# Top-2 mixture of experts: the input through a ring of two buffers, the slot table blanked from three weight tiles

## What was changed

The input of a batch goes to `x_in`, a ring of two buffers, and no longer to one of eight places in the tile of `w2`. A load from the third batch on waits until the batch two before it is normalized. The shared weights are issued after the first batch. The blank rows are no longer one row, stored with a broadcast: VectorE zeroes 24 rows' worth per partition (6192 elements) in each of the tiles `w1`, `w3` and `w2`, GpSimd writes their ids, and three stores of 24, 24 and 23 tiles write `slots_d`. They are issued after the last input load. The expert weights are issued when these stores and that of the spare rows of `sum_d` have landed.

```diff
--- before.py
+++ after.py
@@ -823,6 +823,7 @@
     DVE_ROWS = tuple(b for b in range(NB) if b not in POOL_ROWS)
     RING = 4
     XRING = 8
+    BLANK = (TILES + 2) // 3
     slots_d = nc.dram_tensor("top2_slots", [TILES * P, W_ROW], F32, kind="Internal").ap()
     sum_d = nc.dram_tensor("top2_sum", [T + P, D], F32, kind="Internal").ap()
     with Scope(nc, "top2") as sc:
@@ -869,7 +870,7 @@
                 "t_g_ready", "t_h_ready", "hT_ps", "hT_ready", "t_y_ps", "t_y_ready", 
                 "base_st", "y_var", "y_scale", "yn_ready", "x_out_p", "x_out_v", "dch", "consts", "blank")
         z = {s: sc.sem(s) for s in sems}
-        x_ready = [sc.sem(f"x_ready{b}") for b in range(NB)]
+        x_ready = [sc.sem(f"x_ready{i}") for i in range(2)]
         y_in = [sc.sem(f"y_in{b}") for b in range(NB)]
         xr_in, x_stored = sc.sem("xr_in"), sc.sem("x_stored")
         xg_in = [sc.sem(f"xg_in{i}") for i in range(XRING)]
@@ -877,8 +878,8 @@
         wr_in, ws_in = sc.sem("wr_in"), sc.sem("ws_in")
         rows_of = lambda a: a.rearrange("(b p t) d -> b p t d", t=NT, p=P)
         rows_in = lambda a: a.rearrange("b (p t) d -> b p t d", t=NT)
-        blank = y[:, :, :].rearrange("p i d -> p (i d)")[:, 0:W_ROW]
-        x = w2[:, 0:E * JH, :].rearrange("p (b t) d -> p b t d", t=NT)
+        blanks = [(i * BLANK, min((i + 1) * BLANK, TILES), t.rearrange("p a d -> p (a d)")[:, 0:BLANK * W_ROW]
+                   .rearrange("p (i d) -> p i d", d=W_ROW)) for i, t in enumerate((w1, w3, w2))]
         total = w3.rearrange("p a d -> p (a d)")[:, 0:NB * NT * D].rearrange("p (b t d) -> p b t d", b=NB, t=NT)
         xres = w1.rearrange("p a d -> p (a d)")[:, 0:NB * NT * D].rearrange("p (b t d) -> p b t d", b=NB, t=NT)
         pR = bank[4][:, 0:TT * E].rearrange("p (t e) -> p t e", e=E)
@@ -901,17 +902,20 @@
             def _(sp):
                 sp.dma_start(wr[:, :, :], w["L3_ffn_w_router"].rearrange("(k p) e -> p k e", p=P)).then_inc(wr_in, 16)
                 for b in range(NB):
-                    sp.dma_start(x[:, b, :, :], rows_in(src)[b]).then_inc(x_ready[b], 16)
-                for t, one, k in ((w1, "L3_ffn_ws1", KD), (w3, "L3_ffn_ws3", KD), (w2, "L3_ffn_ws2", JH)):
-                    sp.dma_start(t[:, E * k:, :], w[one].rearrange("(k p) h -> p k h", p=P)).then_inc(ws_in, 16)
-                sp.wait_ge(z["blank"], 2)
-                sp.dma_start(slots_d.rearrange("(i p) d -> p i d", p=P), blank.unsqueeze(1).to_broadcast([P, TILES, W_ROW]))\
-                    .then_inc(z["spare_in"], 16)
-                sp.dma_start(sum_d[T:T + P, :], blank[:, 0:D]).then_inc(z["spare_in"], 16)
+                    if b >= 2:
+                        sp.wait_ge(z["xn_ready"], b - 1)
+                    sp.dma_start(x_in[:, b % 2, :, :], rows_in(src)[b]).then_inc(x_ready[b % 2], 16)
+                    for t, one, k in ((w1, "L3_ffn_ws1", KD), (w3, "L3_ffn_ws3", KD), (w2, "L3_ffn_ws2", JH)):
+                        if b == 0:
+                            sp.dma_start(t[:, E * k:, :], w[one].rearrange("(k p) h -> p k h", p=P)).then_inc(ws_in, 16)
+                sp.wait_ge(z["blank"], 6)
+                for first, end, t in blanks:
+                    sp.dma_start(slots_d[first * P:end * P, :].rearrange("(i p) d -> p i d", p=P), t[:, 0:end - first, :])\
+                        .then_inc(z["spare_in"], 16)
+                sp.dma_start(sum_d[T:T + P, :], blanks[0][2][:, 0, 0:D]).then_inc(z["spare_in"], 16)
+                sp.wait_ge(z["spare_in"], 16 * 4)
                 for e in range(E):
                     for t, many_w, k in ((w1, "L3_ffn_w1", KD), (w3, "L3_ffn_w3", KD), (w2, "L3_ffn_w2", JH)):
-                        if e == 0 and t is w2:
-                            sp.wait_ge(z["xn_ready"], NB)
                         sp.dma_start(t[:, e * k:(e + 1) * k, :],
                                      w[many_w][e].rearrange("(k p) h -> p k h", p=P)).then_inc(z["w_in"], 16)
                 sp.wait_ge(z["sent"], 16 * TOP * TT)
@@ -947,9 +951,9 @@
                 link = Chain(dve, z["dch"]).link
 
                 def stats(b):
-                    dve.wait_ge(x_ready[b], 16)
-                    for t in range(NT):
-                        last = nc.vector.bn_stats(stat[:, b % 2, t, :], x[:, b, t, :])
+                    dve.wait_ge(x_ready[b % 2], 16 * (b // 2 + 1))
+                    for t in range(NT):
+                        last = nc.vector.bn_stats(stat[:, b % 2, t, :], x_in[:, b % 2, t, :])
                     link(last)
                     for t in range(NT):
                         last = nc.vector.bn_aggr(mv[:, b % 2, t, :], stat[:, b % 2, t, :])
@@ -958,7 +962,7 @@
                 def scale(b):
                     dve.wait_ge(z["rstd_ready"], 2 * (b + 1))
                     for t in range(NT):
-                        last = nc.vector.tensor_scalar(xall[:, b * NT + t, 0:D], x[:, b, t, :], mv[:, b % 2, t, 0:1],
+                        last = nc.vector.tensor_scalar(xall[:, b * NT + t, 0:D], x_in[:, b % 2, t, :], mv[:, b % 2, t, 0:1],
                                                        rstd[:, b % 2, t:t + 1], ALU.subtract, ALU.mult)
                     last.then_inc(z["xn_ready"], 1)
 
@@ -967,6 +971,8 @@
                         stats(b)
                     if b >= 1:
                         scale(b - 1)
+                    if 1 <= b <= 3:
+                        nc.vector.memset(blanks[b - 1][2], 0.0).then_inc(z["blank"], 1)
 
                 def shared_product(u):
                     dve.wait_ge(z["g_ready"], u + 1)
@@ -1271,9 +1277,6 @@
                 nc.gpsimd.tensor_scalar(iota_t[:, :], iota_t[:, :], 1.0, 0.0, ALU.mult, ALU.add).then_inc(z["consts"], 1)
                 nc.gpsimd.tensor_copy(xall[:, :, D:D + 1].rearrange("p t a -> p (t a)").bitcast(U32), token[:, :])\
                     .then_inc(z["consts"], 1)
-                nc.gpsimd.memset(blank, 0.0).then_inc(z["blank"], 1)
-                pool.wait_ge(z["blank"], 1)
-                nc.gpsimd.iota(blank[:, D:D + 1].bitcast(U32), [[0, 1]], base=T, channel_multiplier=1).then_inc(z["blank"], 1)
                 for b in range(NB):
                     pool.wait_ge(z["var_ready"], b + 1)
                     nc.gpsimd.tensor_scalar(rstd[:, b % 2, :], mv[:, b % 2, :, 1], EPS, None, ALU.add)\
@@ -1281,7 +1284,13 @@
                     pool.wait_ge(z["rstd_ready"], 2 * b + 1)
                     nc.gpsimd.tensor_tensor(rstd[:, b % 2, :], rstd[:, b % 2, :], c.minus_half[:, 0:NT], ALU.pow)\
                         .then_inc(z["rstd_ready"], 1)
-                pool.wait_ge(z["spare_in"], 16 * 2)
+                    if b == 3:
+                        pool.wait_ge(z["blank"], 3)
+                        for first, end, t in blanks:
+                            ids = t[:, 0:end - first, D:D + 1].rearrange("p i a -> p (i a)").bitcast(U32)
+                            nc.gpsimd.iota(ids, [[0, end - first]], base=T, channel_multiplier=1)\
+                                .then_inc(z["blank"], 1)
+                pool.wait_ge(z["spare_in"], 16 * 4)
                 pool.wait_ge(z["xn_ready"], NB)
                 for i in range(TOP):
                     pool.wait_ge(z["slot_ready"], i + 1)
```

## What the kernel has to compute

```python
def _L3_ffn_ref(x, w_router, w1, w3, w2, ws1, ws3, ws2):
    NUM_EXPERTS, TOP_K = 8, 2           # HIDDEN = SHARED_HIDDEN = 512, D = 256
    xf = x.reshape(-1, D_MODEL)         # 4096 tokens here: x is (8, 512, 256)
    T = xf.shape[0]
    scores = jax.nn.softmax(xf @ w_router, axis=-1)
    expert_weights, expert_indices = jax.lax.top_k(scores, TOP_K)
    cw = jnp.zeros((T, NUM_EXPERTS), dtype=xf.dtype)
    cw = cw.at[jnp.arange(T)[:, None], expert_indices].add(expert_weights)
    h = jax.nn.silu(jnp.einsum('td,edh->teh', xf, w1)) * jnp.einsum('td,edh->teh', xf, w3)
    y = jnp.einsum('teh,ehd->ted', h, w2)
    moe_out = jnp.einsum('te,ted->td', cw, y)
    shared = jax.nn.silu(xf @ ws1) * (xf @ ws3) @ ws2
    out = shared / (TOP_K + 1) + moe_out * (TOP_K / (TOP_K + 1))
...
x = x + _layernorm(_L3_attn_ref(_layernorm(x), ...))
x = x + _layernorm(_L3_ffn_ref(_layernorm(x), ...))    # the stage that the diff touches
return x
```

## Where the time went without the edit

| what | value |
|---|---|
| time, median of 3 runs (lowest to highest) | 5268.96 us (5255.78 to 5280.1) |
| profiled execution: time / span | 5268.96 us / 5267.2 us |
| mean granted TensorE clock | 0.882 |
| busy share of the span: TensorE, VectorE, ScalarE, GpSimd | 78%, 47%, 38%, 39% |
| 4500 to 4590 us, TensorE's granted clock | 0.50 up to 4560, 1.00 from 4570 |
| 4590 to 4670 us, TensorE busy | 25.23 us of 80 |
| 4800 to 5210 us (the expert tiles), TensorE busy | 409.30 us of 410 |

### One profiled run, no edit

The page is one execution under the profiler, slowest core; times in us unless marked ns, Lnnn a source line. Parts: engine busy times, 40 slices in busy tenths (PEclk is TensorE's granted clock), DMA queues, the critical chain, the costliest instruction groups (busy, mean ns, idle before and its releaser), DMA issues. The chain is left out here.

```text
span 5267.2 us, 65167 instructions
## 1 busy us (share of the span) xinstructions
PE 4109.5 (78%) x23438; PEld 2844.5 (54%) x23438; DVE 2474.1 (47%) x4367; ACT 1993.8 (38%) x3621; POOL 2039.0 (39%) x2049
## 2 busy tenths in 40 slices
PE   5697789659999935955888859768887888759995
PEld 2575477336666615952444435446665666535663
DVE  5433552324444465244656612267777778301222
ACT  3212412223323311223555512267777777101222
POOL 3433033222222213652222111158888889231223
PEclk9788877879999967976999989889999999779998
DMA  4631351110000064974244310111111111721224
GB/s 121 214 99 48 84 156 27 55 61 1 17 9 13 9 204 135 297 233 115 86 112 114 86 61 32 38 35 41 45 45 45 45 41 43 240 76 32 46 46 120
DMA packets 311730, 438.12 MB, mean 83 GB/s; under 512 B 68870, under 2 KB 225862, under 8 KB 307286
## 3 DMA queue, kind: packets, MB, share of 16 engines
q1 hardware_dynamic: 288902, 403.60, 25.0%
q0 software_dynamic: 22512, 30.36, 3.1%
HBM read 303.84 MB, written 130.03 MB: 82 GB/s over the span
## 5 line engine op out<-in xcount | busy, mean ns | idle before, releaser
L3126 POOL TENSOR_TENSOR mamba_hC<-mamba_h_t,mamba_cb 128x512 f32<-128x512 f32 x512 | 686.1, 1360 | 163.0 <-DVE mamba_h_t L2674 157.3
L2674 DVE TENSOR_TENSOR_SCAN mamba_h_t<-mamba_dA,mamba_pB 128x512 f32<-128x512 f32 x512 | 606.2, 1210 | 245.3 <-ACT mamba_dA L2830 92.7
L3018 PE MATMUL mamba_pB<-ident,mamba_dBT 128*128 128x128 f32 x2048 | 339.8, 292 | 116.3 <-DVE mamba_h_t L2674 77.5
L3018 PEld LDWEIGHTS mamba_pB<-ident,mamba_dBT 128*128 128x128 f32 x2048 | 248.1, 149 | 272.2 <-DVE mamba_h_t L2674 126.2
L2830 ACT ACTIVATE mamba_dA<-mamba_delta,mamba_a_neg 128x512 f32<-128x512 f32 x512 | 356.6, 713 | 1.0 <-DVE mamba_h_t L2674 0.9
L3027 PE MATMUL mamba_pY<-ident,mamba_hC 128*128 128x128 f32 x2048 | 327.1, 285 | 7.4 <-POOL mamba_hC L3126 6.5
L1665 POOL TENSOR_SCALAR mqa_prob<-mqa_prob,mqa_rinv 128x128 f32<-128x128 f32 (+3 forms) x256 | 136.9, 535 | 484.7 <-DVE mqa_rinv L1462 484.0
L2032 DVE TENSOR_REDUCE mha_nmax<-mha_pM 128x1 f32<-128x384 f32 (+3 forms) x352 | 217.3, 638 | 226.7 <-PE mha_pM L2314 224.3
L1523 ACT ACTIVATE mqa_prob<-mqa_pS,mqa_nmax 128x128 f32<-128x128 f32 (+3 forms) x256 | 134.4, 525 | 459.7 <-DVE mqa_nmax L1456 459.6
L1302 POOL DMA_INDIRECT top_sum<-top_y,top_xg x71 | 110.3, 1554 | 445.1 <-ACT top_y L1112 434.5
L2151 ACT ACTIVATE mha_prob<-mha_pW 128x512 f32<-128x512 f32 (+1 forms) x352 | 190.6, 561 | 236.0 <-PE mha_pW L2332 234.4
(11 more groups left out here) (564 smaller groups left out, 9415.9 us busy)
## 6 DMA issues: line engine op xcount, KB each, us to landing
expert_w<-in_L_ffn_W SPq DMA_DIRECT2D x48, 1024.0 KB
delta_shared<-delta_w SPq DMA_DIRECT2D x64, 576.0 KB, 4.7
mamba_cb<-mamba_c SPq DMA_DIRECT2D x128, 256.0 KB, 3.1
mha_qkT<-mha_parts_d SPq DMA_DIRECT2D x96, 256.0 KB
delta_w<-delta_wst SPq DMA_DIRECT2D x32, 576.0 KB, 2.8
expert_w<-in_L_ffn_W SPq DMA_DIRECT2D x48, 256.0 KB
top_w<-in_L_ffn_w SPq DMA_DIRECT2D x24, 512.0 KB
top_slots<-top_y SPq DMA_DIRECT2D x1, 9159.0 KB, 43.6
```

The costliest lines, as they stand in the source:

```text
L2674: nc.vector.tensor_tensor_scan(h_t[:, n % RH, :], dA[:, n % RA, :], pB[n % 2][:, :], 0.0, ALU.mult, ALU.add).then_inc(z["scan_ready"], 1)
L3018: last = nc.tensor.transpose(pB[n % 2][:, tok(t)], dBT[:, r % RS, t, ct * P:(ct + 1) * P], c.ident[:, :])
L3126: nc.gpsimd.tensor_tensor(hC[:, n % RO, :], h_t[:, n % RH, :], cb[:, r % RC, :], ALU.mult)\
```

## A guess before measuring

The prediction took TensorE's transposes and router products in the last stage's head as the bound; VectorE's memsets and the input ring would delay it. 5268.96 + 16 = 5285 us, range 5246 to 5314.

## Measured

Change in run time: +0.58%.

The changed kernel took 5286.66 us in the median (5253.51 to 5321.34), the kernel before, timed beside it, 5259.82 us (5235.23 to 5297.42). The ratio is 1.0058 (95% interval 1.0037 to 1.0079): slower by 0.58%, which is 30.5 us on 5259.82 (19.5 to 41.6); the two medians alone lie 26.8 us apart, inside that interval. The profiled execution took 5275.74 us, its span is 5274.0 us, its granted clock 0.886.

A forecast was written before the change was run, and what follows sets the result against it.

The forecast's parts named there:

- the forecast of 16 us: Head of the last stage: it ends near 4572.6, 16 us later, and the delay passes to the end nearly whole.
- (1): Start of the last stage's head: the first normalized batch ready at about 4517.
- (2): VectorE's loop in the head: three memsets estimated at 5.3 us each, the first batches 8.3 us apart.
- (3): Input ring in the head: 3.8 us landing plus 3.0 us of work, 6.8 us where no memset hides the load.
- TensorE's head: Transposes and router products at the last stage's start, 5.0 us per batch without a break, setting the end before.
- VectorE's feed: Statistics and scaling in the head, 3.0 us per batch, well ahead of TensorE before the memsets and ring.
- (4): Finish of the head: last batches ready at 4562 and 4564, then 8.6 us of TensorE to the router's end.
- The total of 5285 us: Whole kernel: 5268.96 us before plus the 16 us delay of the last stage's head.
- The likeliest case: Whole kernel: time within 0.5% of the kernel before, chance 0.53.
- the blank store and the expert weights: Last stage: store moves to about 4555, lands within 43.6 us; weights follow, about 34 us; neither adds to the end.
- The strongest case for the other side: ScalarE's stall beside the scatters depends on moved transfers: 5252 us without its longest piece, 5235 without all; faster 0.12.
- the weight loads: Beside the scatters: weight loads now meeting them could lengthen ScalarE's stall, to about 5310 us.

## Looking back

### Why the time rose by 0.58%, and why the forecast of 16 us was too small

- **The main cause: the router's end comes later, and everything behind it on TensorE with it.** The router's products end later because VectorE hands over the normalized batches later. With the last stage run alone, the change moved the router's end from 54.1 to 80.9 us (26.8 us) and the stage's time from 767.45 to 794.54 us (27.1 us). In the full kernel's traces the router's end is 25.4 us later after the stage's first load, and the end of the span 27.7 us; the timed ratio of 1.0058 (1.0037 to 1.0079) is 30.5 us (19.5 to 41.6).
- **It has two parts of about equal size.** With the memsets left out, but the ring of two input buffers and the new place of the shared weights kept, the last stage took 782.08 us, 14.6 us more than before: a load is issued only when a buffer is free, takes 3.3 us to land, and statistics and scaling follow, so a batch comes every 6.5 us, and TensorE could take one every 5.0 us. Some 4.4 us of these 14.6 are the place of the shared weights, an estimate from the run under (1) below. With the three memsets alone it took 782.39 us, 14.9 us more: they stretch three of VectorE's turns from 3.0 to 9.4 us. The sum of 29.5 us is 2.4 us above the whole of 27.1, and by the router's end the two share 5.0 us; in the turns with a memset VectorE never waited for a load.
- **Right: which engine and chain.** The prediction had TensorE's head as what sets the end before, VectorE's feed as what would set it after, and the delay passed on nearly whole. From the router's end to the first expert tile all nine traces that have the scatters show 240.2 to 243.8 us, whichever part of the change they have.
- **Wrong: the size of the head's delay, forecast 16 us, 25.4 us in the trace.** Measured from the stage's first load, four terms were too small. (1) The loads of shared weights ahead of the second batch: the first batch was expected normalized 10.3 us after the first load and was at 13.1 (2.8 us). VectorE takes the statistics of the second batch before it scales the first, so 1.5 MB of weights in between hold up both. With the weights behind the second load the last stage alone took 788.50 us against 792.87 beside it, 4.4 us less. (2) The turns with a memset: 9.4 us instead of 8.3; the three took 28.2 us where the forecast's times had 25 (3.2 us). The memset itself was sized well (5.22 us, forecast 5.3), but VectorE is idle 1.24 us ahead of each, 3.7 us in all. (3) The three turns of the ring behind them: 20.3 us instead of 20 (0.3 us). (4) The finish: the forecast had the eighth batch ready 2 us behind the seventh and added 8.6 us of TensorE's work to it, 10.6 us from the seventh. But the seventh is the late one, and from there TensorE has 13.7 us of work; that is 3.1 us more. 16 + 2.8 + 3.2 + 0.3 + 3.1 = 25.4 us.
- **The total of 5285 us lay close to the measured 5286.66 us by luck of its base.** The base was the 5268.96 us of three runs; timed beside the changed kernel, the kernel before had a median of 5259.82 us. A base 9.1 us too high made up for most of what the delay was too small. The likeliest case was put within 0.5%, and the measured ratio's centre lies just beyond.
- **Right but for about 1 us: the blank store and the expert weights cost nothing where they went.** Measured from the stage's first load, the store was issued 48 us later than before and the weights 51 us later. The first of the weights waited for the stores until 4578.41 us, so these had landed 11 us ahead of the first scatter (4589.58 us), and the weights were there long before their use: the stretch behind the router is as long as before within the spread named above. The exception is in the head. The eighth input load is issued directly ahead of the blank store, and in all six traces with the ring VectorE waited 4.2 to 4.3 us for it, against 3.3 to 3.5 us for those from the third on that it had to wait for (5.2 us once). That load and store slow each other is likely but not shown; no run moves the store alone.
- **The strongest case for the other side fell.** It held that ScalarE's pauses beside the scatters depend on transfers that the change moves, so that 33 us or more might vanish. They stayed (24.63 and 33.01 us before, 24.63 and 37.20 us after). Nor did the weight loads lengthen the stretch behind the router beyond its spread, though the last of them was issued 5 us ahead of the first scatter before and 22 us behind it after. The pauses hang on the scatters: with the 64 scatters left out the last stage of before took 713.57 us (one execution, on another chip) in place of 767.45 us, and no such pause was left. Why ScalarE waits there is open.

### What to carry to other kernels

An input ring saves buffers, but with two places and the next load issued only behind the scaling, its turn is the landing time of a load plus the work on it; set that beside the pace of the engine it feeds (here 6.5 against 5.0 us), and do the same for every instruction put in the feeder's loop. A feeder that is far ahead over the whole stretch (24 us busy in 50) still has no room for such additions at its start. When adding up, follow the last late item, not the last item, through the engine behind it, and run the touched stage alone if the rest of the kernel varies by more than the effect.

### What the runs showed of the hardware

- A VectorE memset of 6192 float32 elements per partition takes 5.22 us, 0.84 ns per element. The Trainium skill, page "VectorE: DVE Perf Modes", section "Zero memsets can be issued as uint32 (trn2)", puts a memset at one cycle per element whatever the type, at 0.96 GHz an estimate of 6.45 us; the measurement decides, and it is shorter. Each of the three memsets of the changed kernel came 1.24 us after the instruction ahead of it though the program has no wait there; the cause is open.
- While GpSimd issues 64 indirect DMAs, 1.27 us apart, ScalarE waits up to 37 us at a time before an activation whose producers in the trace have long ended, and TensorE behind it. In the trace before, TensorE was idle so from 4614 us on, and its granted clock was 0.50 of full speed from 4622 to 4660 us, the lower of its two levels (1.2 of 2.4 GHz). With the scatters left out the last stage took 713.57 us in place of 767.45, and TensorE was busy 92.97 of 100 us where it had been busy 46.91. DMA engines at a share of 0.88 under plain loads did not bring this about: TensorE was busy 35.17 of 40 us beside them.
